# A macaron block on one core: value matrices of the first attention packed in 18 columns into one PSUM bank, small steps in the bank this leaves, normalisations by statistics instructions, and a new order of the steps

**Profile.** The page is one execution under the profiler, slowest core; times in us unless marked ns, Lnnn a source line. Parts: engine busy times, 40 slices in busy tenths (PEclk is TensorE's granted clock), DMA queues, the critical chain, the costliest instruction groups (busy, mean ns, idle before and its releaser), DMA issues.

```text
span 846.6 us, 21304 instructions
## 1 busy us (share of the span) xinstructions
PE 753.4 (89%) x9452; PEld 441.2 (52%) x9463; DVE 551.4 (65%) x660; ACT 467.3 (55%) x538; POOL 435.5 (51%) x259
## 2 busy tenths in 40 slices
PE   3667778888878889998899999999999999999996
PEld 1433344444433544455456556565577555675764
DVE  7599788798757784576777655664554667644036
ACT  3423577877446468865454565556543665645422
POOL 4112634700352030059867877688764876749930
PEclk9855899899888899999999999999999999999999
DMA  8000000000000000000010111101000010101100
GB/s 255 2 1 2 2 3 3 2 3 3 1 2 1 2 2 2 2 2 2 2 27 3 27 28 28 28 27 28 3 27 27 3 27 28 27 27 50 31 1 26
DMA packets 13223, 16.18 MB, mean 19 GB/s; under 512 B 3052, under 2 KB 10572, under 8 KB 13132
## 3 DMA queue, kind: packets, MB, share of 16 engines
q1 hardware_dynamic: 12556, 14.50, 6.1%
q10 hardware_dynamic: 576, 0.33, 0.1%
HBM read 13.26 MB, written 1.17 MB: 17 GB/s over the span
## 4 chain that ended last, share of the span: by engine, by line
PE 71%; DVE 16%; ACT 7%; issue 3%; POOL 1%; DMA 0%; ACTq 0%; DVEq 0%; POOLq 0%
PE ps L1175 18%; PE ps L1124 16%; DVE big L1008 8%; PE ps L1106 7%; PE ps L1154 5%; PE ps L1343 5%; ACT Pr L749 4%; PE ps L1380 3%; PE ps L1348 2%; PE ps L1299 2%; PE ps L1185 2%; PE ps L1293 1%; PE ps L1145 1%; PE ps L1193 1%; PE ps L1334 1%
## 5 line engine op out<-in xcount | busy, mean ns | idle before, releaser
L1032 DVE TENSOR_REDUCE mxb<-ps 128x8 f32<-128x1024 f32 x144 | 172.9, 1220 | 78.0 <-PE ps L1175 57.7
L1008 DVE TENSOR_REDUCE big<-ps 128x8 f32<-128x1024 f32 x144 | 169.7, 1218 | 38.5 <-PE ps L1154 23.8
L749 ACT ACTIVATE Pr<-ps,exp_scale 128x1024 f32<-128x1024 f32 x144 | 154.2, 1114 | 69.0 <-PE ps L1154 53.5
L1175 PE MATMUL ps<-big 64*128 64x128 f16 (+2 forms) x2560 | 169.6, 260 | 4.4 <-DVE big L1028 2.2
L778 ACT ACTIVATE Pr<-ps,exp_scale 128x1024 f32<-128x1024 f32 x112 | 119.9, 1112 | 78.6 <-PE ps L1175 68.4
L1154 PE MATMUL ps<-big 32*128 32x128 f16 (+2 forms) x1280 | 105.6, 293 | 41.3 <-DVE big L1008 19.7
L1175 PEld LDWEIGHTS ps<-big 64*128 64x128 f16 x2560 | 92.6, 94 | 79.6 <-issue 26.4
L605 POOL TENSOR_TENSOR V<-V,Pr 128x1024 f32<-128x1024 f32 x42 | 98.9, 2355 | 37.6 <-ACT Pr L778 22.4
L1124 PE MATMUL ps<-Pr,V1s 128*64 128x128 f32 (+2 forms) x960 | 112.9, 375 | 0.0
L528 POOL TENSOR_TENSOR D<-X,stats 128x1024 f32<-128x1024 f32 x9 | 17.1, 1895 | 181.5 <-DVE stats L944 181.3
L1154 PEld LDWEIGHTS ps<-big 32*128 32x128 f16 x1280 | 42.6, 100 | 117.7 <-DVE big L1008 44.4
(11 more groups left out here) (225 smaller groups left out, 967.4 us busy)
## 6 DMA issues: line engine op xcount, KB each, us to landing
rec_b<-scratch_dram SPq DMA_DIRECT2D x30, 256.0 KB, 4.0
X<-in_x_dram SPq DMA_DIRECT2D x2, 256.0 KB, 3.6
big<-in_pick_rows_dram SPq DMA_DIRECT2D x2, 256.0 KB, 3.5
X<-in_x_dram SPq DMA_DIRECT2D x1, 512.0 KB, 5.3
rec_b<-in_w_q_dram SPq DMA_DIRECT2D x1, 512.0 KB, 6.0
XT<-in_w_k_dram SPq DMA_DIRECT2D x1, 512.0 KB, 6.8
XT<-in_w_v_dram SPq DMA_DIRECT2D x1, 512.0 KB, 7.7
wo_s<-in_w_o_dram SPq DMA_DIRECT2D x1, 512.0 KB, 8.6
```

The costliest lines, as they stand in the source:

```text
L749: a.activation(group_buf[e_no % GROUP_BUFS], by_head(slot), ACT.Exp, scale=exp_scale[0][:, 0:1]).then_inc(slot_act, 1)
L1008: v.tensor_reduce(maxima_of(mall[:, r, 2 * u:2 * u + 2], i), block_view(by_head(slot), i), AX.X, ALU.max, negate=True).then_inc(slot_dve, 1)
L1032: v.tensor_reduce(maxima_of(mxb[:, r], arg), block_view(by_head(slot), arg), AX.X, ALU.max, negate=True).then_inc(slot_dve, 1)
L1175: ins = te.matmul(slot[:, 512 * h + off:512 * h + off + a1 - a0], still[rows], moving[rows], start=q == 0 and k == 0, stop=not goes_on and ...
```

**Starting point.**

- median of 3 runs: 844.86 us (844.75 to 846.84)
- profiled execution: 848.57 us, span 846.6 us
- TensorE (PE) matmuls busy: 753.4 us, 89% of the span
- VectorE (DVE) busy: 551.4 us, 65%
- ScalarE (ACT) busy: 467.3 us, 55%
- GpSimd (POOL) busy: 435.5 us, 51%
- chain that ended last: PE 71%, DVE 16%, ACT 7%, issue 3%, POOL 1%

**Task.**

```python
x = x + 0.5 * int8_ffn(layernorm(x))        # s = 0: quantise rows, matmul by int8 weights, scale, bias
x = x + attention_0(layernorm(x))           # s = 1: 16 heads of 8 channels, rope, causal, output matrix
x = x + 0.5 * int8_ffn(layernorm(x))        # s = 2
x = x + 0.5 * gated_ffn(layernorm(x))       # s = 3: silu(x Wg) * (x Wu), then Wd, hidden 384
x = x + attention_1(layernorm(x))           # s = 4: 16 heads of 64 channels, causal, output matrix
x = x + 0.5 * gated_ffn(layernorm(x))       # s = 5
layernorm(x) = (x - mean) / sqrt(var + 1e-5)     # over the 128 channels
attention: softmax(causal(q k^T / sqrt(d))) v    # 1024 x 1024 scores for every head
```

**Patch.**

- The values of a head are stored as 9 zero columns and 9 columns of values and ones. A matmul of a probability chunk takes 18 columns: values and then zeros for queries 0 to 511, zeros and then values for queries 512 to 1023. All results add up in bank 7; four transposes instead of eight read them out, and the copy to SBUF is of 512 columns instead of 1024.
- Bank 6 is then a slot of its own for `gturn`, `gheads`, `xq` and `scale` until the second attention begins; they leave the ring.
- The normalisations behind the first two: `bn_stats` of each of 8 tiles on VectorE in place of a sum, ScalarE's squares and a second sum; GpSimd makes mean and variance of it. They have 4 or 2 steps in the order instead of 6.
- For the second sequence's queries and keys of the first attention, ScalarE copies the slot out and GpSimd does the rotation that VectorE did. The maxima over the weights of the second attention become sums of squares on ScalarE. GpSimd converts the gated layer's weights at the start.
- At the start VectorE works out the weight scales of the first attention behind the first layer's result instead of ahead of it.
- `ORDER` is new throughout, and `KEEP` has 21 idle matmuls instead of 36.

```diff
...
@@ -44,6 +45,7 @@
 W_SCALE = 1.0 / 127.0
 RING = 3
 SETS = 3
...
 GROUP_BUFS = 6
 CHUNK_BUFS = 6
 KEPT_AT = 1
-REC_AT, NORM_AT, SAVE_AT = 8, 2, 1
+REC_AT, NORM_AT, SAVE_AT = 8, 1, 1
 WO_EARLY = 6
...
 
 def norm_steps(s, b):
-    return [("ln", (s, b), k, "") for k in range(6)]
+    return [("ln", (s, b), k, "") for k in range(4 if s in (0, 2) else 2)]
 
 
 def int_ffn_steps(s, b):
     norm = norm_steps(s, b)
-    return (norm[:3] + [("bias", (s, b), None, "")] + norm[3:]
+    return (norm[:2] + [("bias", (s, b), None, "")] + norm[2:]
             + [("xq", (s, b), None, "A"), ("imm", (s, b), None, "V"), ("intadd", (s, b), None, "")])
 
 
...
     rope = [[("rope", (b, half), k, "") for k in range(4)] for half in range(2)]
-    return (int_ffn_steps(0, b) + turned_norm_steps(1, b) + [("qk", b, 0, "V")] + rope[0][:2] + [("v", b, None, "A")]
-            + rope[0][2:] + [("qk", b, 1, "V")] + rope[1])
+    return (int_ffn_steps(0, b) + turned_norm_steps(1, b) + [("qk", b, 0, "A")] + rope[0][:2] + [("v", b, None, "A")]
+            + rope[0][2:] + [("qk", b, 1, "A")] + rope[1])
...
         "O": [("wo", b, (0, (NP, WO_EARLY)[b], k), "V") for b in range(B) for k in range(WO_PARTS)],
-        "h": (first_steps(1) + [("convert", None, None, ""), ("wmax", 1, None, ""), ("scale", 1, None, "V")]
+        "h": (first_steps(1) + [("scale", 1, None, "V")]
               + [("wsplit", n, None, "") for n in range(3)] + middle_steps(0) + middle_steps(1) + gated_steps(5, 0)),
...
 SLOT_NO = [0] + list(accumulate(int(bool(step[3])) for step in PLAN))
-USER_OF = [n for n, step in enumerate(PLAN) if step[3]]
+ON_SIDE = [bool(step[3]) and step[0] in SIDE and n < AT["weigh", 0, 0] for n, step in enumerate(PLAN)]
+SIDE_USERS = [n for n, side in enumerate(ON_SIDE) if side]
+USERS = [n for n, step in enumerate(PLAN) if step[3] and not ON_SIDE[n]]
+RING_NO = {n: k for k, n in enumerate(USERS)}
...
 KEEP = {
-    ('gmax', 1, (7, 1)): 3,
+    ('gmax', 1, (7, 1)): 1,
     ('gmax', 5, (1, 0)): 1,
-    ('gexp', 4, (6, 0)): 10,
+    ('gexp', 4, (6, 0)): 2,
     ('gmax', 1, (4, 0)): 1,
-    ('gexp', 5, (1, 0)): 6,
-    ('gmax', 7, (5, 1)): 1,
-    ('gexp', 1, (6, 1)): 1,
-    ('gmax', 1, (0, 0)): 1,
-    ('gexp', 4, (5, 1)): 12,
+    ('gexp', 5, (1, 0)): 1,
+    ('gexp', 1, (6, 1)): 2,
+    ('gmax', 1, (0, 0)): 4,
+    ('gexp', 4, (5, 1)): 1,
+    ('gmax', 6, (0, 0)): 3,
+    ('gexp', 0, (7, 0)): 1,
+    ('gmax', 6, (2, 0)): 2,
+    ('gmax', 7, (8, 0)): 1,
+    ('gmax', 6, (8, 0)): 1,
 }
...
+
+def user_before(n):
+
+    users, back = (SIDE_USERS, 1) if ON_SIDE[n] else (USERS, RING)
+    k = users.index(n) - back
+    return users[k] if k >= 0 else None
...
+        V0s = sb("V0s", [P, 2 * VW * B * T * H + VW])
+        V0 = V0s[:, 0:2 * VW * B * T * H].rearrange("p (b t h d) -> p b t h d", b=B, t=T, h=H)
...
         def slot_of(n):
-            return banks(2 * (SLOT_NO[n] % RING), 2)
+            return ps[:, 6, :] if ON_SIDE[n] else banks(2 * (RING_NO.get(n, 0) % RING), 2)
+
+        def values(b, t, h, half):
+            at = 2 * VW * ((b * T + t) * H + h) + VW * (1 - half)
+            return V0s[:, at:at + 2 * VW]
...
-        K_LOADS, W_LOADS, C_LOADS = 4, 7, 9
+        K_LOADS, R_LOADS, W_LOADS, C_LOADS = 4, 3, 4, 9
...
-            g.memset(V0[:, :, :, :, D0].rearrange("p b t h -> p (b t h)"), 1.0).then_inc(slots_set, 1)
+            g.memset(V0[:, :, :, :, 0:VW].rearrange("p b t h d -> p (b t h) d"), 0.0)
+            g.memset(V0s[:, 2 * VW * B * T * H:], 0.0)
+            g.memset(V0[:, :, :, :, VW + D0].rearrange("p b t h -> p (b t h)"), 1.0).then_inc(slots_set, 1)
...
+            pool.wait_ge(raw_in, 16 * R_LOADS)
+            g.tensor_copy(wg_s[:], raw_gu)
+            g.tensor_scalar(wd_s[:], raw_d, W_SCALE, None, ALU.mult).then_inc(converted, 1)
...
-                if kind == "ln":
+                if kind == "ln" and arg == 1:
...
-                        else:
...
-                        g.tensor_tensor(D[:], X[:, b], small(stats[:, 1]), ALU.add).then_inc(ln_centred, 1)
...
-                        pool.wait_ge(ln_summed, no + 1)
-                        total, var, r, t = stats[:, 0], stats[:, 2], stats[:, 4], stats[:, 5]
-                        link(g.tensor_scalar(var, total, 1.0 / P, LN_EPS, ALU.mult, ALU.add))
-                        link(g.tensor_tensor(r, var, minus_s[:, 0], ALU.pow))
-                        link(g.tensor_tensor(t, r, r, ALU.mult))
-                        link(g.tensor_tensor(t, t, var, ALU.mult))
-                        link(g.tensor_scalar(t, t, -0.5, 1.5, ALU.mult, ALU.add))
-                        ins = g.tensor_tensor(r, r, t, ALU.mult)
...
-                        pool.wait_ge(ln_scaled, no + 1)
-                        if s in (0, 2):
-                            link(g.tensor_tensor(W, D[:], small(stats[:, 8]), ALU.mult))
-                            link(g.tensor_tensor(W, W, small(magic_s[:]), ALU.add))
...
-                            g.tensor_scalar(XQ, W, MAGIC, 127.0, ALU.subtract, ALU.min).then_inc(ln_out, 1)
-                        else:
-                            g.tensor_tensor(D[:], D[:], small(stats[:, 4]), ALU.mult).then_inc(ln_out, 1)
+                    pool.wait_ge(ln_moments, no + 1)
+                    even, spread_even, odd, spread_odd = (moments[:, :, k] for k in (1, 2, 4, 5))
+                    total, minus_mean, var, r, t = (stats[:, k] for k in (0, 1, 2, 4, 5))
+                    link(g.tensor_tensor(total, even, odd, ALU.add))
+                    link(g.tensor_scalar(minus_mean, total, -0.5, None, ALU.mult))
...
+                    g.tensor_tensor(D[:], X[:, b], small(minus_mean), ALU.add).then_inc(ln_centred, 1)
+                    g.tensor_tensor(t, even, odd, ALU.subtract)
+                    g.tensor_tensor(var, spread_even, spread_odd, ALU.add).then_inc(ln_read, 1)
+                    pool.wait_ge(ln_read, no + 1)
+                    g.tensor_scalar(var, var, 1.0 / P, LN_EPS, ALU.mult, ALU.add)
+                    link(g.tensor_tensor(t, t, t, ALU.mult))
+                    link(g.tensor_scalar(t, t, 0.25, None, ALU.mult))
+                    link(g.tensor_tensor(var, var, t, ALU.add))
+                    link(g.tensor_tensor(r, var, minus_s[:, 0], ALU.pow))
+                    link(g.tensor_tensor(t, r, r, ALU.mult))
+                    link(g.tensor_tensor(t, t, var, ALU.mult))
+                    link(g.tensor_scalar(t, t, -0.5, 1.5, ALU.mult, ALU.add))
+                    link(g.tensor_tensor(r, r, t, ALU.mult))
+                    if s not in (0, 2):
+                        g.tensor_tensor(D[:], D[:], small(r), ALU.mult).then_inc(ln_out, 1)
+                if kind == "ln" and arg == 3:
...
+                    pool.wait_ge(ln_peak, INT_NO[key] + 1)
...
+                    link(g.tensor_tensor(W, D[:], small(stats[:, 8]), ALU.mult))
+                    link(g.tensor_tensor(W, W, small(magic_s[:]), ALU.add))
...
+                    g.tensor_tensor(XQ, W, small(magic_s[:]), ALU.subtract).then_inc(ln_out, 1)
...
-                        pool.wait_ge(slot_dve, read("V", "qk", b, half))
+                        t0 = 4 * half
+                        r, r2 = (ap[half].rearrange("p t (n d) -> p t n d", d=D0) for ap in (R, R2))
+                        pool.wait_ge(slot_act, read("A", "qk", b, half))
+                        for odd in range(2):
+                            sines = sinT[:, t0:t0 + 4, odd:D0:2].unsqueeze(2).to_broadcast([P, 4, 2 * H, D0 // 2])
+                            ins = g.tensor_tensor(r2[:, :, :, odd:D0:2], r[:, :, :, 1 - odd:D0:2], sines, ALU.mult)
+                        link(ins)
+                        link(g.tensor_tensor(r, r, cosT[:, t0:t0 + 4].unsqueeze(2).to_broadcast([P, 4, 2 * H, D0]), ALU.mult))
                         g.tensor_tensor(R[half], R[half], R2[half], ALU.add).then_inc(rope_sum, 1)
...
-                if kind == "convert":
-                    pool.wait_ge(w_in, 16 * W_LOADS)
-                    g.tensor_copy(wg_s[:], raw_gu)
-                    g.tensor_scalar(wd_s[:], raw_d, W_SCALE, None, ALU.mult).then_inc(converted, 1)
...
-                a.activation(OT, banks(6, 2), ACT.Copy).then_inc(acc0_saved, 1)
+                a.activation(OT, bank(7), ACT.Copy).then_inc(acc0_saved, 1)
...
+            for half in range(2):
+                act.wait_ge(first_mean, half + 3)
+                for t in range(4 * half, 4 * half + 4):
+                    ins = a.activation(W[:, t], X[:, 0, t], ACT.Square, bias=stats[:, 1, t:t + 1],
+                                       accum_out=stats[:, 3, t:t + 1])
+                ins.then_inc(first_squared, 1)
             act.wait_ge(scale_ready, 1)
             w = wkqv_s[:, 0:2 * P].rearrange("p (w c) -> p w c", w=2)
...
-            for half in range(2):
-                act.wait_ge(first_mean, half + 3)
-                for t in range(4 * half, 4 * half + 4):
```

(165 more changed lines are left out.)

49 lines of the change are left out of this document (11 added, 38 removed).

**Effect.** Change in run time: -3.4%.

The kernel after the change takes 817.33 us (814.66 to 822.63), the kernel before, on the same chip, 845.85 us: a ratio of 0.9661, 95% interval 0.9597 to 0.9725. That is 28 us less, where 20 had been forecast, inside the range of 808 to 842 us.

A forecast was written before the change was run, and what follows sets the result against it. PE is always busy from about 400 us, so the gain had to come from the first attention's waits for readers of slots. 4.9 + 2 + 11 + 3 + 1 = 22, less 2: 20 us, giving 825 us, range 808 to 842 us.

The forecast's parts named there:

- The second attention gives nothing: Second attention, from about 400 us: PE always busy at full clock, matmuls unchanged, so next to nothing gained.
- Half of the read-out transposes, 4.9 us of PE: First attention: half of the 64 read-out transposes, which together hold PE for 9.8 us, go, saving 4.9 us of PE.
- Fifteen idle matmuls fewer, 2 us: Idle matmuls on PE: fifteen fewer are 4.4 us, of which 2 us count, since some filled waits.
- Some 15 us of work off VectorE while it sets the pace, as the largest part of 11 us of waits: First attention: VectorE loses some 15 us; with small steps leaving the ring, about 11 of 28 us of PE's waits go.
- Small steps out of the ring: First attention: some 20 small steps leave the ring of three slots; counted within the 11 us of waits, without own size.
- A denser first attention lifts the clock, 3 us: Between 60 and 300 us: denser work should lift PE's clock, worth 3 us.
- The start, 1 us: Start of the kernel: the scales leave VectorE's chain, worth 1 us.
- GpSimd's longer chain, minus 2 us: Normalisation and rotation on GpSimd: the longer chain may hold back the layers between, costing some 2 us.
- the way to a slower kernel: Second sequence's keys: slower GpSimd chain delays them; time near 856 us; slower by over 0.3% had chance 0.08.

**Why the prediction held in total, and which of its steps did not.**

The main cause of the 28 us is neither the new steps nor the new order alone but the two together. The new steps in the old order took 847.16 us against 847.55 before; the old steps in the new order took 853.31 us against 849.10; both together took 817.33 us against 845.85. About half of the gain needs only one place of the order: with the new steps in the old order, and there only the rotation's steps of the second sequence set farther apart, the kernel took 834.65 us against 849.10. The prediction summed the steps and left the order out of its account. Its total was near (20 us forecast), but that is in part luck, as the terms that it added up give nothing by themselves in the old order.

- *The second attention gives nothing.* Right. From its first exponential to the end the kernel takes 480.5 us before and 477.0 us after, with PE busy 99.36 of 100 us between 500 and 600 us.
- *Half of the read-out transposes, 4.9 us of PE.* Near as busy time, 9.8 to 5.5 us. As time of the kernel it didn't show by itself: with the packing kept and the small steps back in the ring it took 830.0 us, with the packing undone as well 827.35 us. The intervals of the two would still hide 4 us. PE idles 65 of the first 330 us, so a transpose less may end nothing sooner.
- *Fifteen idle matmuls fewer, 2 us.* Not found: with all 36 back the kernel took 818.09 us against 817.33, its first attention ended at the same time, and PE was busy 263.4 us up to there against 264.6. A gain of 2 us would still lie inside the intervals of the two ratios.
- *Some 15 us of work off VectorE while it sets the pace, as the largest part of 11 us of waits.* Missed, in size and in effect. VectorE was busy 10.2 us less in the first attention (263.3 to 253.1), as eight statistics instructions cost 2.2 us where 2.6 us or a little more were saved. And with only this relief, in the old order, the kernel took 849.65 us against 847.55: nothing. The two waits of PE for the readers of scores fell from 27.9 to 21.1 us, 7 us and not 11, though all of PE's idle time up to the last exponential fell by 12.3 us.
- *Small steps out of the ring.* Counted within the 11 us, of the new steps taken out singly in the new order this was the one that paid: 9 us by the ratios to before (0.9766 to 0.9661, intervals that just touch), 12.7 by the medians (830.0 to 817.33). Up to the first attention's last exponential PE was idle for 77.1 us without the bank and 65.1 us with it; its two large waits were 14.0 and 11.1 us without and 12.6 and 8.5 us with it. In the old order, bank and packing together gave 849.65 to 847.16 us, within the intervals of both.
- *A denser first attention lifts the clock, 3 us.* Right in direction. The granted clock up to the last exponential was 0.85 of full speed before and 0.88 after, and between 60 and 100 us 0.61 and 0.71; one such stretch says little, as it had 0.62 with all 36 idle matmuls back and the same time of the kernel. PE was busy 11.1 us less up to the last exponential. The transposes explain about 4 us of it. The group of idle matmuls fell by 2 us (17.4 to 15.3), but not by its number, as it came to 14.7 us with all 36 back. So most of the rest seems to be matmuls at the higher of the two levels, 2.4 and 1.2 GHz. That it is the clock was read from the traces and not tried by itself.
- *The start, 1 us.* Right: the first chunk's maximum of the first attention starts at 44.93 us before, 43.97 us after.
- *GpSimd's longer chain, minus 2 us.* Missed as a fixed price: it depends on the order. In the kernel after, ScalarE waits 2.2 us for the rotation and PE 1.9 us for normalised inputs, near what was put down. In the old order it ate what the relief of VectorE could give. The rotation on GpSimd takes 2 x 1.50 + 2.36 + 2.36 = 7.7 us for each half, where VectorE's 2.6 us of products and GpSimd's 2.35 us of sum stood before. In the old order ScalarE's copy of the first half's result comes with one step between. There, with packing and bank undone, ScalarE waited 9.4 us for GpSimd with the exponentials behind it, and PE 8.3 us for ScalarE. With all new steps, setting it back to 13 steps between (for the second half 8 in place of 5), with the value projection and a few score steps moved along, took the kernel from 847.16 to 834.65 us, 12.5 of the 30 us that the new order is worth, and ScalarE's wait to 1.0 us. The prediction named this delay as the way to a slower kernel; it was real, and the order took it out.

The Trainium skill's "GPSIMD Engine Reference", section "Engine selection", says that a two-input elementwise operation is about twice as slow on GpSimd as on VectorE. This trace agrees: the rotation's product of 512 values per partition took 1501 ns on GpSimd, and 682 ns on VectorE. The Trainium skill's "PSUM — Partial Sum Buffer", section "Engine vs sequencer instructions", calls the queues of ScalarE, VectorE and GpSimd strictly first in, first out; the 9.4 us for which ScalarE stood before a copy, with exponentials behind it that started only afterwards, bear that out.

Open: the 15 to 17 us between the old order with the rotation spaced (834.65 us, ratio 0.9842) and the kernel after (817.33 us, ratio 0.9661). Up to the last exponential 14 us of them are idle time of PE, with its busy time the same (264.8 and 264.6 us), so they are waits and not work. Some 10 of them are PE's two large waits for the readers of scores, 17.8 and 13.3 us against 12.6 and 8.5 us after. Which of the other rearrangements takes them out was not tried.

**What to carry to other kernels.**

Where several in-order engines are woven by hand, the cost of moving work from one engine to another isn't only the difference of the busy times but also how long the next engine in the chain stands before the result. Look up who reads the moved result, how many of its steps lie between, and move that reader back by as much as the chain grew; here that decided between 847 and 835 us. A new schedule and new steps have to be tried together: here each alone gained nothing or lost. And a bank freed for the short steps, so that they don't wait behind long readers in a shared ring, was worth some 9 us, where the packing that freed it showed no gain by itself.

**What the runs showed of the hardware that was not expected.**

- A statistics instruction over 128 values per partition took 279 ns on VectorE, so eight of them (2.2 us) cost nearly twice one reduction over the same 1024 values (1.21 us).
- A value matrix of 18 columns loaded in 101 ns, one of 9 in 97 ns; a matmul of 512 columns took 652 ns with 18 and 637 ns with 9. In the new order without the small steps' bank, the matmuls with the values held PE for 83.8 us in all with 18 columns and 84.4 us with 9, so the zero columns cost nothing that shows.
- Fifteen idle matmuls more changed neither the time (818.09 against 817.33 us) nor to speak of the granted clock of the first attention (0.89 against 0.88).
